# Attention: the third query tile ahead of the last keys and values; experts: the last 64 inner columns stacked to 128 rows in the down projection

**Trace summary.** One profiled execution on the slowest core, in us unless ns is written; L12 is line 12 of the kernel. 1 busy time (PEld: TensorE's weight loads), 2 busy tenths in 40 slices (PEclk: granted clock), 3 DMA queues, 4 the chain that ended last, 5 costly groups with the idle time before them and its releaser, 6 DMA issues. The chain is left out here.

```text
span 2049.4 us, 35736 instructions
## 1 busy us (share of the span) xinstructions
PE 1880.5 (92%) x11009; PEld 1629.7 (80%) x11009; DVE 1320.9 (64%) x2677; ACT 1019.9 (50%) x2207; POOL 574.0 (28%) x910
## 2 busy tenths in 40 slices
PE   6998499999999999999999985899969999999997
PEld 4876388887888888888888874888859999999996
DVE  4998366766766767767667664455236666666663
ACT  3544254554554554654555553332126666666663
POOL 2555111111111101111111112120734544555542
PEclk9999699999999999999999995899989999999999
DMA  4343421121121121221211205563657888888883
GB/s 124 125 145 97 155 73 64 44 72 44 64 72 38 70 72 36 72 72 36 72 58 49 72 6 144 174 200 120 130 172 210 224 224 224 224 225 225 223 226 72
DMA packets 145517, 243.17 MB, mean 119 GB/s; under 512 B 43072, under 2 KB 96512, under 8 KB 140352
## 3 DMA queue, kind: packets, MB, share of 16 engines
q1 hardware_dynamic: 125840, 197.86, 31.6%
q0 software_dynamic: 19632, 44.75, 9.9%
HBM read 189.49 MB, written 53.06 MB: 118 GB/s over the span
## 5 line engine op out<-in xcount | busy, mean ns | idle before, releaser
L611 POOL TENSOR_TENSOR rs<-var,aminus_half 128x4 f32<-128x4 f32 (+2 forms) x128 | 129.1, 1009 | 870.2 <-DVE var L913 870.2
L746 PE MATMUL proj_ps<-aw_hi,o_t 128*128 (+3 forms) x768 | 248.4, 405 | 45.2 <-DVE normed L923 45.2
L746 PE MATMUL proj_ps<-aw_hi,hn 128*128 (+2 forms) x768 | 242.9, 398 | 20.3 <-DVE aw_lo L896 16.9
L1888 PE MATMUL egu_ps<-ext_hi,ew_hi 128*128 128x256 f32 x840 | 241.5, 287 | 4.0 <-DVE ext_lo L1951 4.0
L1888 PE MATMUL egu_ps<-ext_hi,ew_lo 128*128 128x256 f32 x840 | 237.8, 283 | 0.0
L1888 PE MATMUL egu_ps<-ext_lo,ew_hi 128*128 128x256 f32 x840 | 236.1, 281 | 0.0
L746 PEld LDWEIGHTS proj_ps<-aw_hi,o_t 128*128 128x128 f32 (+1 forms) x768 | 136.8, 185 | 79.3 <-DVE normed L923 49.0
L746 PE MATMUL kv_ps<-aw_hi,hn 128*92 (+1 forms) x1024 | 192.6, 286 | 5.0 <-DVE aw_lo L896 5.0
L1936 DVE TENSOR_TENSOR ew_lo<-eraw,ew_hi 128x896 fp32r<-128x896 f32 x120 | 130.8, 1090 | 67.0 <-ACT ew_hi L1830 67.0
L1888 PEld LDWEIGHTS egu_ps<-ext_hi,ew_hi 128*128 128x128 f32 x840 | 157.8, 188 | 15.1 <-issue 10.7
L746 PEld LDWEIGHTS proj_ps<-aw_hi,hn 128*128 128x128 f32 (+1 forms) x768 | 133.2, 185 | 43.4 <-issue 21.6
(11 more groups left out here) (220 smaller groups left out, 4714.8 us busy)
## 6 DMA issues: line engine op xcount, KB each, us to landing
hn<-normed_t SPq DMA_DIRECT2D x32, 1472.0 KB, 7.1
eraw<-in_L_ffn_w SPq DMA_DIRECT2D x120, 224.0 KB
eraw<-in_L_ffn_w SPq DMA_DIRECT2D x120, 192.0 KB
eraw<-in_L_ffn_w SPq DMA_DIRECT2D x90, 256.0 KB
sxt<-normed_t SPq DMA_DIRECT2D x8, 1472.0 KB, 8.0
normed_t<-ht POOLq DMA_DIRECT2D x16, 512.0 KB, 4.0
normed_t<-fht SPq DMA_DIRECT2D x16, 512.0 KB, 3.8
xin<-in_x SPq DMA_DIRECT2D x16, 460.0 KB
```

The source lines that it names most:

```text
L611: pool.tensor_tensor(rs[0:R, s, :], var[0:R, s, :], minus_half[0:R, :], ALU.pow)\
L746: mm = pe.matmul(out, lhs, rhs, start=start and n == 0, stop=stop and n == len(pairs) - 1)
L1888: mm = pe.matmul(gu_ps[:, m, k, :], lhs, rhs[:, i, c, :], start=c == 0 and q == 0, stop=c == KC - 1 and q == 2)
```

**Starting point.**

| | before |
|---|---|
| median of 3 runs | 2049.94 us (2049.82 to 2051.01) |
| the profiled execution: its own time | 2051.07 us |
| its span in the trace | 2049.4 us |
| granted TensorE clock, mean | 0.969 |
| busy: TensorE (PE) / VectorE (DVE) / ScalarE (ACT) / GpSimd (POOL) | 1880.5 / 1320.9 / 1019.9 / 574.0 us |
| PE busy from 600 to 800 us (attention) | 190.16 of 200 us, granted clock 1.00 |
| PE busy from 1700 to 1900 us (routed experts) | 200.00 of 200 us, granted clock 1.00, DMA share 0.85 |
| one item's chain in attention: square (ACT), sum (DVE), variance (DVE), power (POOL), normalise (DVE) | 0.60, 0.69, 0.17, 1.01, 0.69 us |
| routed experts, one block | some 16.9 us |
| a high-part copy of 64x512 of `w2` (ACT) | 0.61 us |
| last `ext_lo` of the next block done, next block's first gate-and-up matmul | 1749.49 us, 1750.83 us |
| last scatter of the routing table issued by POOL, routed experts begin | 1497.8 us, 1509.1 us |

**Computes.**

```python
def reference(x, ...):
    h = tok(x, ...)                        # layer norm, 1024 -> 512 projection, layer norm
    h = h + attn(layernorm(h), Wq, Wk, Wv, Wo)
    h = h + ffn(layernorm(h), gate_w, w1, w2, w3, sw1, sw2, sw3, expert_bias)
    return h                               # (128, 23, 512) float32

def attn(x_q, Wq, Wk, Wv, Wo):             # 16 heads of 128, 4 key/value heads, 23 tokens a sequence
    q = qk_norm(einsum('btc,chd->bthd', x_q, Wq))   # a * rsqrt(mean(a*a) + 1e-6)
    k = qk_norm(einsum('btc,chd->bthd', x_q, Wk))
    v = einsum('btc,chd->bthd', x_q, Wv)
    k, v = repeat(k, 4), repeat(v, 4)
    attn = softmax(einsum('bqhd,bkhd->bhqk', q, k) / sqrt(128))
    return einsum('bhqk,bkhd->bqhd', attn, v).reshape(B, Tq, -1) @ Wo

def ffn(x, ...):                           # 2944 tokens, 8 experts, top 2, inner width 448
    routed_in = xf[token_idx] * top_scores_sorted[:, None]
    h = silu(ragged_dot(routed_in, w1, counts)) * ragged_dot(routed_in, w3, counts)
    routed_out = ragged_dot(h, w2, counts)
    out = silu(xf @ sw1) * (xf @ sw3) @ sw2          # the shared expert
    return out.at[token_idx].add(routed_out)
```

**Change tried.** In attention the two last items trade places on every engine: `K` becomes 3, so that query tile 2 is item 2 and the keys are item 3. On TensorE the second half of query tile 2's projection comes ahead of `keys_values(3)`, and its transposes (`turn(2)`) ahead of `output(1)`; the transposes of the keys come after `output(1)`. On ScalarE and VectorE the squares, sums, normalisations and splits follow the same order. In the shared and in the routed experts the last chunk has its low part of the hidden rows written into rows 64 to 127 of `hid_hi`, and `w2_hi` of that chunk holds the same 64 rows twice: two matmuls over 128 rows (against `w2_hi`, and against `w2_lo` with zeros in its lower half) stand for three over 64. ScalarE makes one more 64x512 copy for each expert block.

```diff
-        K = 2
-        TILE_AT = [0, 1, None, 2]
+        K = 3
+        TILE_AT = [0, 1, 2, None]
...
# ScalarE, attention
                 if front:
+                    square(2)
                     square(K)
-                    square(3)
                 if rear:
                     out_high(3)
                 if front:
+                    turned_high(2)
                     values_high()
                     turned_high(K)
-                    turned_high(3)
...
# TensorE, attention
                 if front:
                     turn(1)
+                    query(2, range(2, KC))
                     keys_values(3)
-                    query(2, range(2, KC))
                 if rear:
                     attended(3)
                     output(0)
                 if front:
+                    turn(2)
+                if rear:
+                    output(1)
+                if front:
                     turn(K)
-                if rear:
-                    output(1)
-                if front:
-                    turn(3)
                 if rear:
                     output(2)
...
# VectorE, attention
                 if front:
+                    turned_low(1)
+                    sums(2)
+                if rear:
+                    divide(3)
+                if front:
                     sums(K)
-                    turned_low(1)
-                if rear:
-                    divide(3)
+                    normalise(2)
+                if rear:
+                    out_low(3)
                 if front:
                     normalise(K)
                 if rear:
-                    out_low(3)
-                if front:
-                    sums(3)
+                    add(0)
+                if front:
+                    turned_low(2)
                     values_low()
-                    normalise(3)
-                if rear:
-                    add(0)
+                if rear:
+                    add(1)
                 if front:
                     turned_low(K)
-                if rear:
-                    add(1)
-                if front:
-                    turned_low(3)
                 if rear:
                     add(2)
...
# shared expert, TensorE
                 for c in range(MC):
...
-                    h, hl = hid_hi[0:HCS[c], c, tok], hid_lo[0:HCS[c], c, tok]
+                    if c == MC - 1:
+                        pe.matmul(y_ps[0:R, j % 2, :], hid_hi[:, c, tok], w2_hi[:, c, :], start=False, stop=False)
+                        mm = pe.matmul(y_ps[0:R, j % 2, :], hid_hi[:, c, tok], w2_lo[:, c, :], start=False, stop=True)
+                        continue
+                    h, hl = hid_hi[:, c, tok], hid_lo[:, c, tok]
                     for q, (lhs, rhs) in enumerate(((h, w2_hi), (hl, w2_hi), (h, w2_lo))):
...
# routed experts, ScalarE
+                    if c == MC - 1:
+                        act.copy(w2_hi[LAST:P, i, c, :], raw2[0:LAST, c, :])
                     act.copy(w2_hi[0:HCS[c], i, c, :], raw2[0:HCS[c], c, :]).then_inc(w_hi_done, 1)
...
# routed experts, TensorE
-                        h, hl = hid_hi[0:HCS[c], c, tok], hid_lo[0:HCS[c], c, tok]
+                        if c == MC - 1:
+                            pe.matmul(y_ps[:, half, :], hid_hi[:, c, tok], w2_hi[:, i, c, :], start=False, stop=False)
+                            pe.matmul(y_ps[:, half, :], hid_hi[:, c, tok], w2_lo[:, i, c, :], start=False, stop=True).then_inc(y_done, 1)
+                            continue
+                        h, hl = hid_hi[:, c, tok], hid_lo[:, c, tok]
...
# VectorE, both (and w2_lo's lower half set to zero once)
-                dve.tensor_tensor(hid_lo[0:HCS[m], m, :], hidden[0:HCS[m], m % 2, :],
+                low = hid_hi[LAST:P, m, :] if m == MC - 1 else hid_lo[:, m, :]
+                dve.tensor_tensor(low, hidden[0:HCS[m], m % 2, :],
                                   hid_hi[0:HCS[m], m, :].bitcast(F32), ALU.subtract).then_inc(hid_lo_done, 1)
```

More of the change, by code:

```diff
@@ L881, in step @@
                 if front:
-                    turn(K)
+                    turn(2)
                 if rear:
@@ L885, in step @@
                 if front:
-                    turn(3)
+                    turn(K)
                 if rear:
@@ L1009, in step @@
                 if front:
-                    sums(K)
                     turned_low(1)
+                    sums(2)
                 if rear:
@@ L1014, in step @@
                 if front:
-                    normalise(K)
+                    sums(K)
+                    normalise(2)
                 if rear:
@@ L1018, in step @@
                 if front:
-                    sums(3)
-                    values_low()
-                    normalise(3)
+                    normalise(K)
                 if rear:
@@ L1024, in step @@
                 if front:
-                    turned_low(K)
+                    turned_low(2)
+                    values_low()
                 if rear:
@@ L1028, in step @@
                 if front:
-                    turned_low(3)
+                    turned_low(K)
                 if rear:
@@ L1141, in route_and_share @@
         hid_hi = sb("hid_hi", [P, MC, WT], F32R)
-        hid_lo = sb("hid_lo", [P, MC, WT], F32R)
+        hid_lo = sb("hid_lo", [P, MC - 1, WT], F32R)
         ht_ps = ctx.enter_context(nc.psum_tensor("fht_ps", [P, KC, P], F32))
@@ L1397, in step @@
                 if known(u) and u == 1 and i < MC:
+                    if i == MC - 1:
+                        act.copy(w2_hi[LAST:P, i, :], raw2[0:LAST, i, :])
                     act.copy(w2_hi[0:HCS[i], i, :], raw2[0:HCS[i], i, :]).then_inc(w_hi_done, 1)
@@ L1459, in down @@
                         pe.wait_ge(hid_lo_done, MC * v + c + 1)
-                    h, hl = hid_hi[0:HCS[c], c, tok], hid_lo[0:HCS[c], c, tok]
+                    if c == MC - 1:
[3 more added lines that the diff above has]
+                    h, hl = hid_hi[:, c, tok], hid_lo[:, c, tok]
                     for q, (lhs, rhs) in enumerate(((h, w2_hi), (hl, w2_hi), (h, w2_lo))):
-                        mm = pe.matmul(y_ps[0:R, j % 2, :], lhs, rhs[0:HCS[c], c, :], start=c == 0 and q == 0,
-                                       stop=c == MC - 1 and q == 2)
+                        mm = pe.matmul(y_ps[0:R, j % 2, :], lhs, rhs[:, c, :], start=c == 0 and q == 0, stop=False)
                 mm.then_inc(y_done, 1)
@@ L1562, in step @@
                 if known(u) and u == 1 and i < MC:
+                    if i == MC - 1:
+                        dve.memset(w2_lo[LAST:P, i, :].bitcast(F32), 0.0)
                     dve.wait_ge(w_hi_done, KC + i + 1)
@@ L1684, in run_experts @@
         hid_hi = sb("ehid_hi", [P, MC, SLOTS], F32R)
-        hid_lo = sb("ehid_lo", [P, MC, SLOTS], F32R)
+        hid_lo = sb("ehid_lo", [P, MC - 1, SLOTS], F32R)
         y = sb("y", [P, HALVES, DIM])
@@ L1907, in down @@
                         tok = slice(half * P, half * P + P)
-                        h, hl = hid_hi[0:HCS[c], c, tok], hid_lo[0:HCS[c], c, tok]
+                        if c == MC - 1:
+                            pe.matmul(y_ps[:, half, :], hid_hi[:, c, tok], w2_hi[:, i, c, :], start=False, stop=False)
+                            pe.matmul(y_ps[:, half, :], hid_hi[:, c, tok], w2_lo[:, i, c, :], start=False, stop=True)                                .then_inc(y_done, 1)
+                            continue
+                        h, hl = hid_hi[:, c, tok], hid_lo[:, c, tok]
                         for q, (lhs, rhs) in enumerate(((h, w2_hi), (hl, w2_hi), (h, w2_lo))):
[L1910 to L1913, removed]
+                            mm = pe.matmul(y_ps[:, half, :], lhs, rhs[:, i, c, :], start=c == 0 and q == 0, stop=False)
                     if c < MC - 1:
@@ L1929, in _ @@
         def _(dve):
+            dve.memset(w2_lo[LAST:P, :, MC - 1, :].bitcast(F32), 0.0)
             def step(after, front, rear):
```

**Effect.** New time over old: 0.964, so faster.

The changed kernel takes 1976.28 us (median of 4 runs, 1975.05 to 1977.87) against 2049.88 us before, a ratio of 0.964 with a 95% interval of 0.9625 to 0.9655: 73.6 us or 3.6% faster. The profiled execution has a span of 1974.8 us at a mean granted clock of 0.966 (before 0.969).

The account below looks back on a forecast made before the run. The prediction took TensorE to bound attention and both expert stages. Gains of 47 (attention) + 12 (shared expert) + 20 (routed experts) = 79 us gave 1971 us, range 1962 to 1990.

Parts of the forecast that it names:

- The attention term: Attention: normalising of query tile 2 no longer holds up the output projection; 1.5 to 1.6 us back per step, counted 47 us.
- The strongest objection: Attention: keys, normalised and split last, hold up next step's scores over 4 us in 31 steps, 2095 us; chance of slower 0.02.
- the shared gain: Shared expert: 0.52 us per tile, 12 us for 24 tiles, passed on since table's scatters end 11 us before stage's end.
- 22 us less 2: Routed experts: a block takes 1.17 instead of 1.91 us, 22 us for 30 blocks, less 2 us taken off.
- the 2 us: Routed experts: deduction for ScalarE's added 0.5 us copy and TensorE's earlier arrival eating nearly all of 1.3 us of slack.

**Why the forecast of 1971 us held, and where its steps missed.**

The forecast was 1971 us, in a range of 1962 to 1990, and the kernel takes 1976.3. Attention gave 6 us more than forecast, the shared expert with the change to the routed stage 8 us less, and the routed experts 3 us less. The errors partly cancel, so that the total came within 5 us is in part luck.

**What made the kernel faster is the wait that attention lost.** Each attention step projects query tile 2 into the PSUM bank that the second output tile needs, and that output waited until the tile had been squared, summed, raised to the power and normalised: 45.2 us in 31 waits. With the tile computed ahead of the last keys and values these waits are gone, a step takes 29.33 instead of 31.02 us, and with the reordering alone the kernel took 1998.5 us, a ratio of 0.9745. That is 52 of the 74 us. The stacked chunk alone gave 24 us (2027.2 us), so the two parts, 76 us together beside the 74 measured, add up within the spread of the runs.

**The attention term was forecast at 47 us and measured at 53.** The mechanism was right: the chain of query tile 2 ends ahead of TensorE's request, the keys' chain hides behind an output tile, and the one wait for `k_t` that is left costs 1.1 us. The size was too low by the part of the gap that is not labelled as a wait. From the old transposes to the next matmul 1.94 us passed, 1.45 of them marked as waiting; the same transposes followed without a wait take 0.27 us, so 1.67 us came back in each step. The forecast had taken 1.5 to 1.6 and then the lower end.

**The strongest objection did not come true.** The keys, now last, might have held up the next step's scores, for 2095 us. They don't: an output tile of 2.8 us stands between their transposes and the scores, and the copy and the split of `k_t` take 0.5 us each.

**The step that failed: the shared gain was to pass on in full.** The forecast had 12 us there and passed all of it on, since the last scatter of the routing table was issued 11 us ahead of the stage's end. But in the kernel before the scatters had landed only 2.0 us after that issue, and GpSimd then drained for 4.23 us, to 1504.2; the stage opened at 1509.1, so there were under 5 us of room and not 11. In the changed kernel the last addition ends at 1446.2, GpSimd drains until 1450.6, and the routed stage opens at 1450.9, 4.6 us behind the addition, where 0.8 us pass when the addition comes last. Before that, 3 us more go into the waits for the next window's input (9.1 us in three waits, 5.8 in one with the old chunk): its load is issued when the window's gate-and-up matmuls are through, and the down matmuls that hide it became shorter. The down matmuls became 1.69 us shorter in each window of three tiles (23.91 us from window to window before, 22.22 now), 13.5 us in 8 windows; the changed kernel keeps about 4 of it: with the old chunk in the shared expert and everything else as changed it took 1980.4 us against 1976.3. The two losses above are some 7 us of the 9 missing; the rest was not followed up.

**The routed experts were forecast at 22 us less 2, and gave 17.** Three sizes are in it.
- The missing matmuls are worth what their starts say, two times 0.233 us a block, 14 us in 30 blocks.
- Contraction over 64 rows between matmuls over 128 cost 0.38 us a block by itself, 11 us in 30 blocks. At both changes of height the weight load started only with its matmul, where between equal heights it starts 0.23 us ahead. With the same three matmuls over 128 rows, half of them zeros, in both expert stages the kernel took 1982.0 us, against 1998.5 over 64 rows. So most of the stacking's gain, 16.5 us, is to be had without saving a matmul. The forecast saw 0.28 of the 0.38 us, since it stopped at the first matmul behind the 64 rows and the next start is late too, by 0.11 us. The Trainium skill says in TensorEngine Tiling (Array Packing), Key Properties, "Mode switching requires drain"; by that rule a change between 64 and 128 rows would leave such gaps on the way in and out, and the traces agree in both places. Whether it is a drain that holds the loads back can't be read from the trace.
- ScalarE's added copy took 7.5 us back by the blocks' distances (8.9 by the kernels' times), where 2 were allowed. The forecast saw that it would use up nearly all of the 1.34 us by which the next block's rows were ready, and took what was left for enough; the 2 us had no working. It put the copy at 0.5 us where the profile has 0.62, and 0.62 with the 0.74 us by which TensorE was to come earlier is already more than the 1.34. And the low part of the next block's rows must be ready for the weight load, which starts with the matmul ahead, 0.23 us before its own: it came 0.21 us behind that place. The first matmul of the block then starts 0.11 or 0.22 us late in nearly all blocks, with the next start another 0.10 us late. With the copy moved behind the rows' split the low part is ready 0.38 us ahead of the load, the blocks are 16.11 us apart instead of 16.32 and 16.43, and the kernel took 1967.4 us. No line of TensorE's waits shows this: the gap lies under the modelled time of the matmul before, and only the starts and the weight load's own idle time (0.39 us) tell it.

**Settled and open.** The main cause is shown by the run with the reordering alone, the cost of 64 rows and that of the added copy by a run each, and the loss at the stage's end by the sequencer's records. Why GpSimd's drain takes 4.23 us there, and what holds the weight load back when the height changes, stays open.

**What to carry to other kernels.**

Where two items share a queue of post-processing, put first the one whose buffer somebody waits for, and last the one with a long stretch of work ahead of its reader. Price a gap on TensorE from start to start, through the second matmul behind it, since neither the idle column nor the first start shows it whole. Before a saving in one stage is counted, look at what else ends that stage and the loads it hides (when they are complete and the engine has drained, not when they are issued). Measure whether an operand is in time against its weight load, which stands one matmul ahead, and not against the matmul: ready 0.21 us behind that place was too late here, and 0.38 us ahead was enough.

**What the runs showed of the hardware.**

- A block of 64-row matmuls between 128-row ones cost 0.38 us: starts of 0.32, 0.34, then 0.23 between equals, 0.32 on leaving, and 0.23 instead of 0.12 behind the first matmul of 256 columns. With zeros for the other 64 rows all four were gone, and the weight loads started 0.23 us ahead of their matmuls again.
- A weight load whose rows were ready 0.21 us behind the start of the matmul ahead of its own started only with its own matmul, which came 0.11 or 0.22 us late; one whose rows were ready 0.38 us ahead of that start was on time. The table of TensorE's waits shows neither.
- At the end of the routing stage GpSimd drained for 4.23 us in the kernel before and in all the runs here, after the last of 48 scatters had landed, 2.0 to 2.8 us behind its issue. In the three runs with the shared expert's chunk stacked this drain ended the stage: the next one opened 0.25 us behind it.
